# Another order of the score masks, the half angles and ScalarE's feed-forward steps in a state-space block

## The chip, the cores and the metric

The kernel runs on 1 core of one Trainium2 chip. The metric is the device time of one execution in microseconds: the median of 3 runs is 567.1 us (566.43 to 567.71). A core has a matrix engine (TensorE, "PE" in the rows, with its weight loads as "PEld"), a vector engine (VectorE, "DVE"), a scalar engine for activations (ScalarE, "ACT"), GpSimd ("POOL") and SyncE ("SP"), which here only issues DMAs. Each engine works through its own list of instructions in order; semaphores tie them together.

## The reference, cut to what matters

The input has 16 sequences of 512 tokens with 128 features. A layer norm comes first. Behind it stand two branches, which are multiplied: a block with a linear recurrence and a gated feed-forward, and a matrix product of tokens quantised to int8.

```python
xn = layernorm(x)
# block s: mixer on rmsnorm(xn)
z, xBC, dt_raw = split(rmsnorm(xn) @ in_proj_w.T)
u, B, C = split(silu(conv4(xBC)))              # B, C normalised per token
dt = softplus(dt_raw + dt_bias)                # one per head
S = 1 / (1 + dt**2 * A)
w = S * (w - dt * A * ys + dt * B * u); ys = ys + dt * w; o = ys . C   # per token
h = xn + ((o + D * u) * silu(z)) @ out_proj_w.T
s = h + (silu(hn @ gate_w.T) * (hn @ up_w.T)) @ down_w.T               # hn = rmsnorm(h)
# branch g: int8 tokens
g = silu(int8_matmul(round(xn / scale), weight_q) * scale * weight_scale + bias)
return x + s * g
```

## The kernel before

The recurrence is an oscillator with damping for each head and state. The kernel writes it as a rotation by an angle times a decay, so that a sequence can be computed in chunks of 128 tokens: scores of queries against keys within a chunk, masked to be causal, times the tokens `u`, plus a term from the state that the chunks before left. The angle comes from an arctangent, its sums over time from a scan.

Sequences go in pairs (8 pairs, 1024 tokens each). `stage(k, par)` finishes pair k and prepares pair n = k + 1; in it stands, engine by engine, an order written out by hand. Stage -1 only prepares, stages 0 to 6 do both, stage 7 only finishes. Stages -1 and 0 stand alone, then a loop runs two stages a turn, then the last three stand alone. Stages 0 to 5 also normalise the input of pair k + 2.

The first part of a stage, as TensorE sees it: transposes of the next pair's tokens into W0, the projection of B and C into Y, of `dt` into W0 (`project_step`), the scores of the first sequence into W1 and W2 (`scores(k, 0)`), state terms, then outputs. `outputs_within(k, b, c_)` multiplies the masked scores `gs` with `uT` and writes one half of W0 for each c_ (two heads each); `outputs_from_state` adds the states' part; then come the second sequence's scores, the transposes of the quantised tokens, and the second sequence's outputs.

VectorE masks the scores (`mask_scores(k, b, c_)`, L995), makes `dt` with ScalarE (a first half that is capped, L1088; then exp and log on ScalarE; then L1097), adds up the chunk states (`advance_state`, L1002 and L1006), scans the decays (L1109), gates the outputs (`gate_outputs`, L1014 and L1019), and multiplies the half angle (L1115), from which ScalarE takes the arctangent (L845); VectorE turns that into turns (L1126), scans and rounds them, and ScalarE takes sines (L859 to L862).

The last part of a stage is the feed-forward in three gates, of 128, 128 and 96 features. `gate(f)` on ScalarE (L889) is the SiLU of the gate's product, in `sg`; VectorE multiplies it with the other product (`feed(f)`, L1073). TensorE waits for the SiLU of one gate ahead of the next products that need its PSUM tensor: `gate_up(k, W2, 0, 2)` waits for the second SiLU (`gsilu` 3k + 2), and the z projection of the next pair into W2 for the third (3k + 3). ScalarE has more to do in that part: the SiLU of `u` (`silu_u`), the scaling of the quantised branch (`scale_quantised`, L762), the normalisation of pair k + 2 (`normalise`, L776, eight instructions), the copy of `uT` (`evacuate_u`, L737), the own blocks of the queries (`place_own_queries`, L788).

Of the kernel before, what the change touches and what calls it, by code (L numbers as in the profile page):

```python
# [66 lines left out]
def build(nc, x, w_in, w_rep, w_gu, w_out, w_down, w_q, cols, rows, out):  # L67
# [3 lines left out]
    with ExitStack() as ctx:  # L71
# [129 lines left out]
        def c(k, n=1):  # L201
            return col[:, k:k + n]
# [188 lines left out]
        def _(pe):  # L391
# [18 lines left out]
            def project_step(nxt, b):  # L410
                return mm(W0[HL * b:HL * b + HL, 0:SEQ], wrep[:], xrT[:, nxt, b, TAPS - 1:], start=True, stop=True)
# [144 lines left out]
            def stage(k, par):  # L556
# [44 lines left out]
                if cur:  # L601
                    state_terms(k, 0, 0)
                    state_terms(k, 0, 1)
                    if has_n:
                        pe.wait_ge(dt_ready, n + 1)
                    else:
                        pe.wait_ge(s_ready, 2 * k)
                    outputs_within(k, 0, 0)
                    state_terms(k, 0, 2)
                    outputs_from_state(k, 0, 0)  # L610
                    outputs_within(k, 0, 1)
                    outputs_from_state(k, 0, 1)
                    scores(k, 1)
# [105 lines left out]
        def _(act):  # L719
# [76 lines left out]
            def stage(k, par):  # L796
# [11 lines left out]
                if has_n:  # L808
# [34 lines left out]
                    act.preload_act_table_set("trig_and_small")  # L843
                    act.wait_ge(atan_in, n + 1)
# [6 lines left out]
                    act.wait_ge(xqT_mm, n + 1)  # L851
                    A(xqT[:, nxt, :], Yb, ACT.Copy).then_inc(xqT_ready, 1)
# [48 lines left out]
                if has_n:  # L901
                    silu_u(1)
                if cur and has_norm(k):
                    normalise(k + 2, par)
                if cur:
                    gate(1)
                    scale_quantised(k, par, 1)
                if cur and has_n:
                    place_own_queries(n)
                if has_n:  # L910
                    if not cur:
                        act.wait_ge(z_mm, 2 * n + 1)
                        A(sz[:, 0, :], W2[:], ACT.Silu).then_inc(sz_ready, 1)
                    evacuate_u(n, 0, W1)
                if cur:
                    gate(2)
                if has_n:
                    evacuate_u(n, 1, W1 if cur else W2)
                    if cur:
                        act.wait_ge(z_mm, 2 * n + 1)  # L920
                        A(sz[:, 0, :], W2[:], ACT.Silu).then_inc(sz_ready, 1)
                    evacuate_keys(n, 0)
# [9 lines left out]
        def _(dve):  # L932
# [131 lines left out]
            def stage(k, par):  # L1064
# [12 lines left out]
                if has_n:  # L1077
# [10 lines left out]
                    V.tensor_scalar(dt[:], W0[:, 0:SEQ], c(C_DTB), 40.0, ALU.add, ALU.min).then_inc(sp_min, 1)  # L1088
                if cur:
                    mask_scores(k, 0, 0)  # L1090
                if has_n:
                    round_quantised(n)
                    if not cur:
                        token_stats(k + 2)

                    dve.wait_ge(sp_ln, n + 1)
                    V.scalar_tensor_tensor(dt[:], W0[:, 0:SEQ], c(C_DTB), dt[:], ALU.add, ALU.max).then_inc(dt_ready, 1)  # L1097
                    dve.wait_ge(ss_mm, n + 1)
                    V.tensor_scalar(bcs[:], Y[:, 0:BCW], 1e-19, None, ALU.max).then_inc(ss_guard, 1)
                if cur:  # L1100
                    mask_scores(k, 0, 1)
                    advance_state(k, 0, range(CB - 1))
# [7 lines left out]
                if cur:  # L1110
                    gate_outputs(k, par, 0)
                if has_n:
# [8 lines left out]
                if cur:  # L1121
                    mask_scores(k, 1, 0)
                    mask_scores(k, 1, 1)
# [140 lines left out]
```

## Time and profile before

| what | value |
|---|---|
| median of 3 runs | 567.1 us (566.43 to 567.71) |
| profiled execution, whole time | 566.45 us |
| its span, first to last instruction | 564.7 us |
| mean granted TensorE clock | 0.908 of full |
| busy: TensorE, VectorE, ScalarE, GpSimd | 447.3, 397.7, 353.3, 192.0 us |
| work of DMA queues (main queue) | 16.1% of 16 engines' span |

The page and the answers come from one profiled execution; their times are microseconds from its first instruction. A row of the timeline gives the start, the length, the engine, the line, the operation, the tiles that it writes and reads, its shape and a count of merged instructions; in brackets stands how long the engine had been idle before it and what ended that. Lengths of matmul groups are modelled to their ends. The granted clock is a share of full speed: 1.00 is 2.4 GHz and 0.50 is 1.2 GHz.

### The profile page before, as it was taken

How to read it: one execution, taken by the hardware profiler on the slowest of the kernel's cores; microseconds unless marked ns; L12 is line 12 of the kernel's file. 1: busy time of each engine (PE TensorE's matmuls, PEld its weight loads, DVE VectorE, ACT ScalarE, POOL GpSimd, SP SyncE). 2: the span in 40 equal slices, each digit the busy share in tenths (PEclk: the TensorE clock that was granted, in tenths of full speed). 3: DMA queues.
4: the chain of work that ended last, by engine and by line, in shares of the span. 5: the costliest groups of instructions: out<-in, count | busy, mean ns of one | idle time of the engine just before them, and what ended most of it. 6: DMA issues, size and time to landing. Idle time of an engine off the chain costs nothing. (4 is left out here: it accounts for less than half of the span.)

```text
span 564.7 us, 12102 instructions
## 1 busy us (share of the span) xinstructions
PE 447.3 (79%) x4784; PEld 292.7 (52%) x4784; DVE 397.7 (70%) x652; ACT 353.3 (63%) x681; POOL 192.0 (34%) x209
## 2 busy tenths in 40 slices
PE   0631879797988979887887988888897988898795
PEld 0210566364744657354753657445663657456654
DVE  5893788758894778838885679937886578954621
ACT  1772766866577666875568675776669575670251
POOL 5223410446106440437105460257204421073006
PEclk9966879988998979989898979989799989998999
DMA  6015000312022010312013010312002020212001
GB/s 191 3 37 117 3 1 9 79 32 75 4 56 62 20 59 2 80 39 78 3 40 77 20 58 2 80 38 74 4 20 62 2 76 2 51 30 77 2 0 37
DMA packets 34118, 24.05 MB, mean 43 GB/s; under 512 B 4625, under 2 KB 29457, under 8 KB 34065
## 3 DMA queue, kind: packets, MB, share of 16 engines
q1 hardware_dynamic: 34064, 23.28, 16.1%
q8 instruction: 40, 0.66, 0.5%
q14 instruction: 14, 0.11, 0.1%
HBM read 10.07 MB, written 4.19 MB: 25 GB/s over the span
## 5 line engine op out<-in xcount | busy, mean ns | idle before, releaser
L499 PE MATMUL W<-hnT,wgu 128*128 128x512 f32 (+1 forms) x192 | 100.6, 666 | 23.0 <-ACT sg L889 13.5
L364 POOL TENSOR_TENSOR ke<-kc,fac 128x1024 f32<-128x1024 f32 x8 | 15.4, 1928 | 188.8 <-DMA fac<-fx 188.8
L499 PEld LDWEIGHTS W<-hnT,wgu 128*128 128x128 f32 (+1 forms) x192 | 35.0, 195 | 72.9 <-issue 36.6
L464 PE MATMUL W<-gs,uT 128*64 128x128 f32 x512 | 47.7, 345 | 28.5 <-DVE dt L1097 16.0
L1073 DVE TENSOR_TENSOR ff<-sg,W 128x1024 f32<-128x1024 f32 (+1 forms) x23 | 28.0, 1217 | 59.1 <-ACT sg L889 34.4
L396 PE MATMUL W<-xrT,win 128*128 128x512 f32 x128 | 62.2, 610 | 2.9 <-DVE u L986 2.9
L986 DVE SCALAR_TENSOR_TENSOR u<-W,col,u 128x1018 f32<-128x1018 f32 (+2 forms) x48 | 60.7, 1278 | 1.1
L464 PEld LDWEIGHTS W<-gs,uT 128*64 128x64 f32 x512 | 37.8, 175 | 34.3 <-issue 20.6
L522 PE MATMUL W<-wd,ff 128*128 128x128 f32 (+1 forms) x384 | 44.4, 275 | 0.1
L522 PEld LDWEIGHTS W<-wd,ff 128*128 128x128 f32 (+1 forms) x384 | 43.7, 191 | 1.4 <-DVE ff L1188 1.0
L995 DVE TENSOR_TENSOR gs<-W,row 128x1024 f32<-128x1024 f32 x32 | 38.2, 1218 | 3.8 <-PE W L436 3.8
L384 POOL TENSOR_TENSOR g<-g,h 128x512 f32<-128x512 f32 x16 | 21.3, 1330 | 50.7 <-ACT g L927 43.3
L474 PE MATMUL W<-q,sbd 128*128 128x128 f32 x192 | 36.8, 340 | 0.2
L374 POOL TENSOR_TENSOR g<-g,row 128x1024 f32<-128x1024 f32 x8 | 18.8, 2348 | 50.8 <-ACT g L762 50.8
L474 PEld LDWEIGHTS W<-q,sbd 128*128 128x128 f32 x192 | 30.2, 235 | 6.0 <-issue 4.6
L396 PEld LDWEIGHTS W<-xrT,win 128*128 128x128 f32 x128 | 22.1, 192 | 20.8 <-issue 17.2
L743 ACT ACTIVATE hn<-h 128x128 f32<-128x128 f32 x64 | 18.8, 295 | 21.3 <-DVE h L1027 21.3
L1014 DVE SCALAR_TENSOR_TENSOR u<-u,col,W 128x512 f32<-128x512 f32 x32 | 23.9, 746 | 10.7 <-PE W L474 10.5
L436 PE MATMUL W<-qc,kc 32*32 32x128 f32 x2048 | 30.5, 278 | 0.0
L1033 DVE TENSOR_TENSOR h<-W,h 128x512 f32<-128x512 f32 x16 | 11.0, 685 | 27.2 <-PE W L522 27.2
L417 PE MATMUL W<-row,u 128*128 128x128 f32 x128 | 18.2, 292 | 13.6 <-ACT u L893 13.6
L436 PEld LDWEIGHTS W<-qc,kc 32*32 32x32 f32 x2048 | 24.5, 103 | 8.5 <-issue 5.7
(156 smaller groups left out, 985.9 us busy)
## 6 DMA issues: line engine op xcount, KB each, us to landing
xa<-in_x SPq DMA_DIRECT2D x8, 512.0 KB, 3.8
kc<-kx SPq DMA_DIRECT2D x32, 128.0 KB, 2.4
qd<-qx SPq DMA_DIRECT2D x32, 128.0 KB, 2.4
xf<-in_x SPq DMA_DIRECT2D x8, 512.0 KB, 4.8
out<-res SPq DMA_DIRECT2D x16, 256.0 KB, 2.3
fac<-fx SPq DMA_DIRECT2D x32, 19.0 KB, 1.8
row<-in_rows SPq DMA_DIRECT2D x1, 384.0 KB, 4.4
wgu<-in_w_gu SPq DMA_DIRECT2D x1, 352.0 KB, 4.6
```

The costliest lines, as they stand in the source:

```text
L374: TT(g[:], g[:], row[:, R_WS, :].unsqueeze(1).broadcast_to([P, NT, P]), ALU.mult).then_inc(g_wscaled, 1)
L384: TT(g[:, cc], g[:, cc], h[:, cc], ALU.mult).then_inc(sg_done, 1)
L396: return mm(W[:, SEQ * b:SEQ * b + SEQ], w, xrT[:, par, b, TAPS - 1:], start=True, stop=True)
L436: i_ = mm(G[SUB * i:SUB * i + SUB, P * j:P * j + P], kc[r, CB * b + j, SUB * i:SUB * i + SUB], qc[r, CB * b + j, i, :], start=True, stop=True)
L464: mm(W0[DH * e:DH * e + DH, SEQ * c_ + P * j:SEQ * c_ + P * j + P], uT[:, CB * b + j, DH * hh:DH * hh + DH], gs[:, hh, P * j:P * j + P], s ...
L474: i_ = mm(W0[:, SEQ * c_ + P * j:SEQ * c_ + P * j + P], sbd[:, j - 1, P * c_:P * c_ + P], q0[:, CB * b + j, :], start=False, stop=True, sk ...
L499: return mm(W[0:w, SEQ * b:SEQ * b + SEQ], wgu[:, which, P * f:P * f + w], hnT[:, SEQ * b:SEQ * b + SEQ], start=True, stop=True)
L522: i_ = mm(W0[:, P * j:P * j + P], ff[0:w, f, P * j:P * j + P], wd[0:w, f, :], start=(f == 0), stop=(f == 2))
L986: V.scalar_tensor_tensor(uv, W[:].rearrange("p (b t) -> p b t", b=BP)[:, :, 0:SEQ - sh], c(C_CW + TAPS * c_ + i), uv, ALU.mult, ALU.add).t ...
L995: V.tensor_tensor(gs[:, 2 * c_:2 * c_ + 2, :].rearrange("p h (c t) -> p (h c) t", t=P), chunks((W1, W2)[c_][:]), mask, ALU.mult).then_inc( ...
L1014: V.scalar_tensor_tensor(u[:, par, c_, tt], u[:, par, c_, tt], c(C_D + c_), W0[:, SEQ * c_:SEQ * c_ + SEQ], ALU.mult, ALU.add).then_inc(sk ...
L1073: V.tensor_tensor(ff[0:w, f, :], sg[0:w, :], (W1, W0, W0)[f][0:w, :], ALU.mult).then_inc(ff_ready, 1)
```

## The change

The projection of `dt` goes into the second half of W0, and VectorE reads it there. On TensorE the first sequence's outputs of the first two heads stand ahead of the wait for `dt`; those of the other two stand behind that wait, and both ahead of the third state term. On VectorE both masks of the first sequence stand behind its scores, the rounding of the quantised tokens goes between the second and the third chunk state, and both masks of the second sequence stand ahead of the half angle. On ScalarE the copy of the quantised tokens goes ahead of the arctangent; in the feed-forward the second gate comes directly behind the SiLU of `u`, the first copy of `uT` behind it, the normalisation of pair k + 2 between the scaling of the second sequence and the third gate, and the own queries behind the second copy of `uT`. Stage -1 keeps its order; stage 7 keeps it but for TensorE's first outputs.

```diff
--- before.py
+++ after.py
@@ -408,7 +408,7 @@
                 i_.then_inc(sem, 1)
 
             def project_step(nxt, b):
-                return mm(W0[HL * b:HL * b + HL, 0:SEQ], wrep[:], xrT[:, nxt, b, TAPS - 1:], start=True, stop=True)
+                return mm(W0[HL * b:HL * b + HL, SEQ:], wrep[:], xrT[:, nxt, b, TAPS - 1:], start=True, stop=True)
 
             def u_to_tokens(half, n, par, W):
                 for j in range(CB):
@@ -601,14 +601,14 @@
                 if cur:
                     state_terms(k, 0, 0)
                     state_terms(k, 0, 1)
+                    if not has_n:
+                        pe.wait_ge(s_ready, 2 * k)
+                    outputs_within(k, 0, 0)
                     if has_n:
                         pe.wait_ge(dt_ready, n + 1)
-                    else:
-                        pe.wait_ge(s_ready, 2 * k)
-                    outputs_within(k, 0, 0)
+                    outputs_within(k, 0, 1)
                     state_terms(k, 0, 2)
                     outputs_from_state(k, 0, 0)
-                    outputs_within(k, 0, 1)
                     outputs_from_state(k, 0, 1)
                     scores(k, 1)
                 if has_n:
@@ -841,6 +841,9 @@
                             act.wait_ge(ss_ln, 4 * n + i)
                         A(bcs[:], bcs[:], fn, **arg).then_inc(ss_ln, 1)
                     act.preload_act_table_set("trig_and_small")
+                    if cur:
+                        act.wait_ge(xqT_mm, n + 1)
+                        A(xqT[:, nxt, :], Yb, ACT.Copy).then_inc(xqT_ready, 1)
                     act.wait_ge(atan_in, n + 1)
                     A(sr[:], sr[:], ACT.Arctan).then_inc(atan, 1)
 
@@ -848,8 +851,8 @@
                     A(lam[:], sr[:], ACT.Sin, scale=2.0).then_inc(lam_ready, 1)
                     if not cur:
                         last_tap(n, 1, nxt)
-                    act.wait_ge(xqT_mm, n + 1)
-                    A(xqT[:, nxt, :], Yb, ACT.Copy).then_inc(xqT_ready, 1)
+                        act.wait_ge(xqT_mm, n + 1)
+                        A(xqT[:, nxt, :], Yb, ACT.Copy).then_inc(xqT_ready, 1)
                 if cur:
                     evacuate_keys(k, 1)
                 if not has_n:
@@ -900,23 +903,24 @@
                     scale_quantised(k, par, 0)
                 if has_n:
                     silu_u(1)
+                if cur:
+                    gate(1)
+                if cur and has_n:
+                    evacuate_u(n, 0, W1)
+                if cur:
+                    scale_quantised(k, par, 1)
                 if cur and has_norm(k):
                     normalise(k + 2, par)
                 if cur:
-                    gate(1)
-                    scale_quantised(k, par, 1)
-                if cur and has_n:
-                    place_own_queries(n)
+                    gate(2)
                 if has_n:
                     if not cur:
                         act.wait_ge(z_mm, 2 * n + 1)
                         A(sz[:, 0, :], W2[:], ACT.Silu).then_inc(sz_ready, 1)
-                    evacuate_u(n, 0, W1)
-                if cur:
-                    gate(2)
-                if has_n:
+                        evacuate_u(n, 0, W1)
                     evacuate_u(n, 1, W1 if cur else W2)
                     if cur:
+                        place_own_queries(n)
                         act.wait_ge(z_mm, 2 * n + 1)
                         A(sz[:, 0, :], W2[:], ACT.Silu).then_inc(sz_ready, 1)
                     evacuate_keys(n, 0)
@@ -1085,21 +1089,24 @@
                     if not cur:
                         scale_later_weights()
                     dve.wait_ge(dt_mm, n + 1)
-                    V.tensor_scalar(dt[:], W0[:, 0:SEQ], c(C_DTB), 40.0, ALU.add, ALU.min).then_inc(sp_min, 1)
+                    V.tensor_scalar(dt[:], W0[:, SEQ:], c(C_DTB), 40.0, ALU.add, ALU.min).then_inc(sp_min, 1)
                 if cur:
                     mask_scores(k, 0, 0)
-                if has_n:
-                    round_quantised(n)
+                    mask_scores(k, 0, 1)
+                if has_n:
                     if not cur:
+                        round_quantised(n)
                         token_stats(k + 2)
 
                     dve.wait_ge(sp_ln, n + 1)
-                    V.scalar_tensor_tensor(dt[:], W0[:, 0:SEQ], c(C_DTB), dt[:], ALU.add, ALU.max).then_inc(dt_ready, 1)
+                    V.scalar_tensor_tensor(dt[:], W0[:, SEQ:], c(C_DTB), dt[:], ALU.add, ALU.max).then_inc(dt_ready, 1)
                     dve.wait_ge(ss_mm, n + 1)
                     V.tensor_scalar(bcs[:], Y[:, 0:BCW], 1e-19, None, ALU.max).then_inc(ss_guard, 1)
                 if cur:
-                    mask_scores(k, 0, 1)
-                    advance_state(k, 0, range(CB - 1))
+                    advance_state(k, 0, range(2))
+                    if has_n:
+                        round_quantised(n)
+                    advance_state(k, 0, (2,))
                 if has_n and not cur:
                     convolve(n, nxt, 0, W1)
                 if has_n:
@@ -1109,6 +1116,8 @@
                     V.tensor_tensor_scan(big[:], reset[:], lg[:], 0.0, ALU.mult, ALU.add).then_inc(big_ready, 1)
                 if cur:
                     gate_outputs(k, par, 0)
+                    mask_scores(k, 1, 0)
+                    mask_scores(k, 1, 1)
                 if has_n:
 
                     dve.wait_ge(sr_steps, 3 * n + 3)
@@ -1118,9 +1127,6 @@
                     dve.wait_ge(ss_ln, 4 * n + 4)
                     reused(dve, rep_mm, 2 * n)
                     V.tensor_tensor(bcn[:], bc[:], bcs[:], ALU.mult).then_inc(bcn_ready, 1)
-                if cur:
-                    mask_scores(k, 1, 0)
-                    mask_scores(k, 1, 1)
                 if has_n:
                     dve.wait_ge(atan, n + 1)
                     V.tensor_scalar(lg[:], sr[:], 2.0 / TWO_PI, None, ALU.mult).then_inc(turns, 1)
```

## Rows read from the trace of the kernel before

**Rows 1.** The page: busy time, share of the span and instructions of each engine.

```profile
PE 447.3 (79%) x4784; PEld 292.7 (52%) x4784; DVE 397.7 (70%) x652; ACT 353.3 (63%) x681; POOL 192.0 (34%) x209
```

**Rows 2.** Windows: us; busy us (instructions) by engine; granted clock; DMA share, GB/s.

```profile
245.00:310.00 65.00, 55.45 (x599) 35.90 (x598) 47.73 (x78) 44.64 (x88) 23.18 (x25) 0.92 0.17 43
...
266.90:272.90 6.00, 5.65 (x46) 4.63 (x46) 5.20 (x8) 5.76 (x10) 1.46 (x2) 0.50 0.01 3
...
277.72:280.35 2.63, 2.63 (x36) 2.12 (x36) 2.60 (x3) 1.31 (x2) 0.00 (x0) 1.00 0.00 0
...
307.20:310.50 3.30, 3.30 (x5) 1.01 (x5) 0.95 (x1) 2.56 (x5) 2.44 (x2) 0.50 0.53 159
```

**Rows 3.** Sums of waits: who waited for whom; us in total, times, longest.

```profile
PE W L464 <- DVE dt L1097: 16.0, 7, 2.4
...
PE W L499 <- ACT sg L889: 13.5, 7, 2.2
...
PE W L464 <- DVE gs L995: 12.6, 9, 1.5
```

**Rows 4.** Timeline of VectorE, first part of one stage.

```profile
263.41 1.22 DVE L995 TENSOR_TENSOR gs<-W,row 128x1024 f32<-128x1024 f32 x1 [0.33 <-PE W L436]
264.55 0.68 DVE L976 TENSOR_SCALAR xq<-hn 128x1024 bf16<-128x1024 f32 x1
265.95 0.75 DVE L1097 SCALAR_TENSOR_TENSOR dt<-W,col,dt 128x512 f32<-128x512 f32 x1 [0.72 <-ACT dt L822]
...
269.67 0.48 DVE L1006 SCALAR_TENSOR_TENSOR sbd<-sbd,fac,X 128x256 f32<-128x256 f32 x1 [0.56 <-PE X L449]
...
273.99 0.75 DVE L1014 SCALAR_TENSOR_TENSOR u<-u,col,W 128x512 f32<-128x512 f32 x1 [0.92 <-PE W L474]
...
275.45 0.74 DVE L1115 SCALAR_TENSOR_TENSOR sr<-dt,omega,sr 128x512 f32<-128x512 f32 x1
...
276.44 2.35 DVE L995 TENSOR_TENSOR gs<-W,row 128x1024 f32<-128x1024 f32 x2
278.71 0.42 DVE L1126 TENSOR_SCALAR lg<-sr 128x512 f32<-128x512 f32 x1
```

**Rows 5.** Timeline of ScalarE, the same stretch.

```profile
276.23 0.63 ACT L845 ACTIVATE sr<-sr 128x512 f32<-128x512 f32 x1 [3.08 <-DVE sr L1115]
...
277.42 1.00 ACT L852 ACTIVATE xqT<-Y 128x1024 bf16<-128x1024 bf16 x1
```

**Rows 6.** Timeline of TensorE's matmuls, the same stretch.

```profile
264.76 0.30 PE L449 MATMUL X<-uT,keT 128*32 128x64 f32 x2 [0.34 <-issue]
266.83 1.97 PE L464 MATMUL W<-gs,uT 128*64 128x128 f32 x16 [1.77 <-DVE dt L1097]
...
273.88 1.91 PE L436 MATMUL W<-qc,kc 32*32 32x128 f32 x128
...
277.72 1.09 PE L464 MATMUL W<-gs,uT 128*64 128x128 f32 x16 [1.38 <-DVE gs L995]
```

**Rows 7.** Timeline of ScalarE, feed-forward part of the stage before.

```profile
237.63 3.17 ACT L776 ACTIVATE xn<-xa,st 128x128 f32<-128x128 f32 x8
240.71 1.00 ACT L889 ACTIVATE sg<-W 128x1024 f32<-128x1024 f32 x1
241.62 1.11 ACT L762 ACTIVATE g<-Y,xscl 128x128 f32<-128x128 f32 x4
...
243.56 1.02 ACT L737 ACTIVATE uT<-W 128x1024 f32<-128x1024 f32 x1
```

**Rows 8.** Timeline of TensorE's matmuls, the same feed-forward part.

```profile
238.51 1.04 PE L417 MATMUL W<-row,u 128*128 128x128 f32 x8
241.77 5.37 PE L499 MATMUL W<-hnT,wgu 128*96 128x512 f32 x8 [2.22 <-ACT sg L889]
...
247.85 1.88 PE L396 MATMUL W<-xrT,win 128*128 128x512 f32 x4
```

**Rows 9.** Timeline of TensorE's matmuls, the stage without a normalisation.

```profile
499.29 3.67 PE L499 MATMUL W<-hnT,wgu 128*96 128x512 f32 x8 [0.24 <-ACT sg L889]
```

## The prediction

> **What bounds the kernel now.** I read the page first, then the windows, then the sums of waits, then the timeline of one stage engine by engine. On the page TensorE is busy 79% of the span, VectorE 70%, ScalarE 63% [rows 1]. No engine is full, so the order of the work sets the time. A stage takes about 65 us, and in it TensorE is granted 0.92 of its clock on average [rows 2], so a part of its busy time is work at the lower level. The finer windows show where: 0.50 (1.2 of 2.4 GHz) for 6.0 us behind the wait for `dt`, and 0.50 for 3.3 us behind the wait for the second gate's SiLU [rows 2]. The sums of waits give those two, 16.0 us in 7 times and 13.5 us in 7 times [rows 3], and beside them the wait for the masks, 12.6 us in 9 times, longest 1.5 us [rows 3], behind which the clock stays at 1.00 [rows 2]. So in each stage TensorE loses the wait itself and then half of what it does while the clock is low. Part 1 below is worked out in the stage whose scores are masked at 263.41, part 2 in the feed-forward that ends the stage before it (its low stretch is shown one stage later, from 307.20 on).
>
> **Part 1: score masks, `dt` in the other half of W0, half angles later.** Today TensorE has its state terms done at 265.06 and waits 1.77 us for `dt` [rows 6], because the projection of `dt` lies in the half of W0 into which the first outputs go. With the projection in the other half, the first outputs need only the first mask, which ends at 264.63 [rows 4]; they start at 265.1, when the state terms are done. The second mask now follows the first: 264.6 to 265.8, before the 265.95 at which VectorE takes up `dt` [rows 4]. It fills the 0.72 us that VectorE idles there together with the 0.68 us of rounding [rows 4] that moves away. So `dt` is ready at 266.7 as today, and the mask costs nothing there; without that cover it would cost its 1.2 us.
> At full clock sixteen of the output matmuls take 1.09 us [rows 6], so the first outputs end at 266.2, and TensorE waits some 0.6 us for `dt` instead of 1.77. I expect the clock to stay up. Then the 5.65 us of work in the low stretch [rows 2] shrink by half, 2.8 us; with the wait that goes (1.77) and about 1.0 us of short waits that stay, the second sequence's scores come 3.6 us earlier than 273.88 [rows 6], at 270.3, and end at 272.2.
> VectorE gains less, and VectorE then decides. Its idle times there are 0.72 before `dt`, 0.56 before the third state, 0.92 before the second output [rows 4]. The first is filled as said (0.15 left); the rounding, 0.68 us, moves in front of the third state and hides the second; the third goes because TensorE is early. That makes it 2.05 us ahead when it comes to the second sequence's masks, and scores are there. These masks (2.35 us) now precede the half angle (275.45 today) [rows 4]: ScalarE's arctangent, released at 276.23 [rows 5], stays where it is: 275.45 - 2.05 + 2.35 = 275.75, later by 0.3. But what VectorE does with the arctangent waited until 278.71 because of the masks [rows 4]; it now follows at once, near 277.0, with 0.3 us of waiting left. The turn chain, on which the sines, keys and queries hang, comes 2.20 - 0.15 - 0.30 = 1.75 us earlier.
> The copy of the quantised tokens, 1.00 us [rows 5], moves into the 3.08 us in which ScalarE waits for the half angle [rows 5]: it costs nothing. What is queued behind the later arctangent on ScalarE is the copy of the second sequence's keys; it lands about 278.2 and TensorE waits about 1.0 us for it, yet sooner than today.
> New stall: the second sequence's first outputs now wait for their mask from about 272.7 to 274.5, 1.8 us, where it was 1.38 [rows 6]. If the clock falls behind it, TensorE is late for the third state term, and of the 1.75 some 1.5 remain. Upper bound: in the longest case the `dt` wait is 2.4 [rows 3], 0.6 more than here; I allow half of that, 2.05. Lower bound: the clock falls as today behind the remaining short waits; outputs and state work then reach VectorE about 0.6 late, 1.1. I take 1.7, near the row of the stage that I worked out. Seven stages have a next pair to project: 7 x 1.7 = 11.9 us.
>
> **Part 2: ScalarE's order in the feed-forward.** Today the normalisation of pair k+2, 3.17 us, stands in front of the second gate's SiLU, which comes at 240.71 [rows 7]; TensorE ends its transposes at 239.55 and waits 2.22 us, and its next eight matmuls take 5.37 us at low clock [rows 8]. In the stage that has no normalisation the same eight take 3.67 us after a wait of 0.24 [rows 9]. So, with the normalisation moved, TensorE goes on at 239.8 (1.97 earlier), does the eight in 3.67 (1.70 less), and ends the next transposes at 244.3.
> ScalarE then sets the third gate: SiLU to 239.7, copy of `uT` 1.02, scaling 1.11, normalisation 3.17 [rows 7], so the third SiLU runs from 245.0 to 246.05. The z projection waits for it: it starts at 246.1 instead of 247.85 [rows 8], 1.75 us earlier, behind a new idle time of 1.8 us. If the clock falls there, the 3.30 us at 0.50 behind today's wait [rows 2] are the price: half of it, 1.65, and 0.1 remains of 1.75, because TensorE alone sets the way from the z projection to the stage's end.
> Whether 1.8 us bring the clock down is the open point. The rows: idle 1.38 with 1.00 behind it; idle 1.77 and 2.22 with 0.50 behind them [rows 2, 6, 8]. So 1.8 lies at the short end of those that did. I take four stages of six as falling and two as not: 2 x 1.75 + 4 x 0.1 = 3.9 us. (Six stages have a normalisation; in the seventh the wait is 0.24 already, and nothing is gained.)
> On this the Trainium skill, "TensorE: Matmul & The Clock Gate", Part 1 (The HAM clock gate), says that the default state is throttled, that activity releases it, and that the gate's watch doesn't reset when a kernel starts, so that the place of the change varies. By it the same idle time can bring the clock down in one stage and not in the next; the sum would be that of rival A or of rival B by mere chance. No row here shows one idle time with both ends.
> Costs at nothing: placing the own queries, moved behind the copy of `uT`, is needed by the next stage's scores over 10 us later; the load of the next tokens, which SyncE starts when the normalisation is done, starts 4 us later, and VectorE first reads it in the next stage.
>
> **The sum.** 11.9 + 3.9 = 15.8 us off the profiled execution's 566.45 us (span 564.7 and 1.75 around it) gives 550.65; the median of the runs is 567.1, 0.65 above it, so 551.3.
>
> **Rivals.**
> A: the clock falls behind neither new wait. 7 x 1.9 + 6 x 1.75 = 23.8: 543.3 us; with the bound 2.05 for part 1, 542.2. For it: 1.5 us of waiting for masks never brought it down; against it: 1.77 did.
> B: the clock falls behind both in every stage: 7 x 1.5 + 6 x 0.1 = 11.1, so 556.0 us. Chance bears on it as on A.
> C: the clock falls behind the short waits for `dt` too: 7 x 1.1 + 0.6 = 8.3, so 558.8 us.
> D, slower: the half angle behind the masks. If TensorE's second scores don't come earlier (a conflict in W0, or another wait in front), masks run 275.8 to 278.15 and the half angle ends at 278.85, 2.65 us later than today; VectorE gets the arctangent at 279.5 instead of 278.71 [rows 4], 0.8 late in each of seven stages, 5.6, of which part 2 gives back 0.6: 572.1 us. It decides from the point at which the second scores gain less than 0.8 us; I forecast 3.6.
> E, no change: those scores gain just about those 0.8 us, so that part 1 ends at zero and the clock falls behind the third gate: 566.5 us. It is also what comes of it if the change only swaps one wait for another of its size.
>
> **How the numbers follow.** Forecast 0.55, A 0.15, B 0.12, C 0.10, E 0.03, D 0.05. The range, 542 to 559, reaches from A with its bound to C. About 0.2% is what a measurement of this kernel can tell from no change. Faster by more than that: 0.55 + 0.15 + 0.12 + 0.10 = 0.92; same 0.03; slower 0.05.
>
> **What would show it.** TensorE's wait for `dt` before the outputs falls from 2.3 us on average to under 1; the windows behind it read 1.00; the idle time before the second sequence's outputs grows to 1.8 us; the second-gate wait is 0.3 us and its eight matmuls take 3.7; a wait of about 1.8 us for the third SiLU stands before the z projection, with 0.50 behind it in most stages; the arctangent follows the copy of the quantised tokens. If the stage still takes 65 us although those waits are gone, VectorE's half-angle chain or the z wait has taken their place, and part 1 or part 2 is wrong by its own sum.

## The result, and the profile after

The changed kernel takes 538.2 us (median of 4 runs, 537.28 to 540.74) against 567.4 us: 0.949 of the time before, 95% interval 0.946 to 0.953. The forecast was 551.3, the range 542 to 559. The direction was right and the time lies below the range. The profiled execution took 537.68 us with a span of 535.9, so 28.8 us less than the one before.

The page first, the line of [rows 1]:

```profile
PE 423.3 (79%) x4784; PEld 274.8 (51%) x4784; DVE 397.8 (74%) x652; ACT 352.8 (66%) x681; POOL 196.5 (37%) x209
```

TensorE, which does the same matmuls, is busy 24 us less; VectorE and ScalarE are busy as long as before. So what went is low clock and waits. Windows of the changed kernel, columns as in [rows 2]: the stage that answers to the one in [rows 2]; the first sequence's outputs, which ran at 0.50 before; the second sequence's outputs in that stage; and the time behind the third gate's SiLU in the stage before and in this one.

```profile
245.62:306.22 60.60, 53.02 (x598) 34.64 (x599) 46.58 (x75) 44.57 (x88) 22.79 (x25) 0.97 0.18 46
255.10:258.20 3.10, 2.97 (x36) 2.44 (x36) 2.97 (x6) 2.97 (x5) 0.00 (x0) 1.00 0.00 0
...
263.80:266.30 2.50, 2.50 (x20) 1.84 (x18) 2.10 (x5) 1.73 (x3) 0.00 (x0) 0.50 0.00 0
235.91:239.30 3.39, 3.39 (x19) 2.38 (x20) 3.02 (x4) 3.17 (x4) 0.85 (x1) 1.00 0.54 160
297.60:301.00 3.40, 3.40 (x19) 2.39 (x20) 2.96 (x4) 3.18 (x5) 0.82 (x1) 1.00 0.51 154
```

The stage takes 60.6 us at a mean clock of 0.97, where it had about 65 at 0.92. The first outputs now run at 1.00, and so does what follows the new wait for the third gate, in all six stages that have it. In this stage the clock falls once, behind the masks of the second sequence. Sums of waits, to be held against [rows 3]:

```profile
PE W L464 <- DVE gs L999: 16.2, 15, 2.0
...
PE W L396 <- ACT sg L892: 8.1, 6, 1.3
...
PE W L464 <- DVE dt L1102: 6.9, 7, 1.4
```

The wait for `dt` is down from 16.0 to 6.9 us, the one for the second gate from 13.5 to 1.9, and in its place stand 8.1 us for the third gate, about 1.35 each time, where the prediction had 1.8. TensorE in the first part of that stage, as in [rows 6]:

```profile
252.91 1.09 PE L464 MATMUL W<-gs,uT 128*64 128x128 f32 x16 [0.25 <-DVE gs L999]
255.08 1.09 PE L464 MATMUL W<-gs,uT 128*64 128x128 f32 x16 [1.07 <-DVE dt L1102]
...
258.35 1.90 PE L436 MATMUL W<-qc,kc 32*32 32x128 f32 x128
...
262.77 1.81 PE L464 MATMUL W<-gs,uT 128*64 128x128 f32 x16 [1.96 <-DVE gs L999]
```

The second scores begin 12.7 us after the stage's first transposes (245.62), before 16.5 (257.39 to 273.88): 3.8 us earlier, with 3.6 forecast. The same stretch with all engines, reduced to the copy of the quantised tokens, the masks, the half angle, the arctangent and what VectorE does with it, as in [rows 4, 5]:

```profile
261.41 1.02 ACT L846 ACTIVATE xqT<-Y 128x1024 bf16<-128x1024 bf16 x1
261.50 2.35 DVE L999 TENSOR_TENSOR gs<-W,row 128x1024 f32<-128x1024 f32 x2
...
263.76 0.74 DVE L1124 SCALAR_TENSOR_TENSOR sr<-dt,omega,sr 128x512 f32<-128x512 f32 x1
...
264.54 0.63 ACT L848 ACTIVATE sr<-sr 128x512 f32<-128x512 f32 x1 [2.11 <-DVE sr L1124]
265.20 0.43 DVE L1132 TENSOR_SCALAR lg<-sr 128x512 f32<-128x512 f32 x1 [0.36 <-ACT sr L848]
```

The copy stands ahead of the arctangent, the arctangent waits 2.11 us for the half angle, and VectorE idles 0.36 us for the arctangent (0.3 forecast). The feed-forward, all engines, as in [rows 7, 8]:

```profile
228.93 1.02 ACT L892 ACTIVATE sg<-W 128x1024 f32<-128x1024 f32 x1 [0.98 <-PE W L499]
229.85 1.02 ACT L737 ACTIVATE uT<-W 128x1024 f32<-128x1024 f32 x1
...
230.01 3.67 PE L499 MATMUL W<-hnT,wgu 128*96 128x512 f32 x8 [0.24 <-ACT sg L892]
...
230.76 1.14 ACT L762 ACTIVATE g<-Y,xscl 128x128 f32<-128x128 f32 x4
...
231.75 3.19 ACT L776 ACTIVATE xn<-xa,st 128x128 f32<-128x128 f32 x8
...
234.83 1.02 ACT L892 ACTIVATE sg<-W 96x1024 f32<-96x1024 f32 x1
...
235.91 1.98 PE L396 MATMUL W<-xrT,win 128*128 128x512 f32 x4 [1.35 <-ACT sg L892]
```

TensorE goes on 0.24 us after its transposes, and its eight matmuls take 3.67 us. ScalarE's rows from 228.93 to 234.83 are the sum that the prediction made; the section on the prediction comes back to them.

Where the 28.8 us lie, from the profiled executions: from a stage's first transposes (L567) to the first transposes of `u` (L417), seven stages took 46.3 to 46.9 us before and 44.2 to 44.9 after, together 14.5 us less (2.06 a stage); from there to the down projection (L522), six stages took 11.5 and now 9.4 to 9.5, together 12.2 us less (2.03 a stage); from the down projection of stage 6 to the end, 58.84 became 56.42, 2.4 us less. The sum is 29.1; the first of these stages begins 0.2 later.

### The profile page after: what moved, and what is told of

It reads as the page before. It is cut to its first block and busy times, and to the rows that moved or that the text cites. A ratio compares the mean times of both kernels' runs of the same rounds, so it can differ in the third digit from the quotient of the medians.

```text
span 535.9 us, 12102 instructions
## 1 busy us (share of the span) xinstructions
PE 423.3 (79%) x4784; PEld 274.8 (51%) x4784; DVE 397.8 (74%) x652; ACT 352.8 (66%) x681; POOL 196.5 (37%) x209
## 5 line engine op out<-in xcount | busy, mean ns | idle before, releaser
L499 PE MATMUL W<-hnT,wgu 128*128 128x512 f32 (+1 forms) x192 | 90.9, 610 | 11.1 <-DVE u L990 7.3
L499 PEld LDWEIGHTS W<-hnT,wgu 128*128 128x128 f32 (+1 forms) x192 | 32.3, 181 | 54.1 <-issue 28.2
L464 PE MATMUL W<-gs,uT 128*64 128x128 f32 x512 | 37.2, 290 | 23.2 <-DVE gs L999 16.2
L522 PE MATMUL W<-wd,ff 128*128 128x128 f32 (+1 forms) x384 | 44.4, 275 | 0.1
L522 PEld LDWEIGHTS W<-wd,ff 128*128 128x128 f32 (+1 forms) x384 | 43.7, 191 | 1.4 <-DVE ff L1194 1.0
L464 PEld LDWEIGHTS W<-gs,uT 128*64 128x64 f32 x512 | 29.4, 143 | 29.2 <-issue 13.1
L436 PE MATMUL W<-qc,kc 32*32 32x128 f32 x2048 | 31.6, 278 | 1.3 <-issue 1.3
L474 PE MATMUL W<-q,sbd 128*128 128x128 f32 x192 | 29.5, 291 | 0.8
L892 ACT ACTIVATE sg<-W 128x1024 f32<-128x1024 f32 (+1 forms) x24 | 24.6, 1023 | 8.4 <-PE W L499 7.9
L417 PE MATMUL W<-row,u 128*128 128x128 f32 x128 | 18.2, 292 | 13.7 <-ACT u L896 13.7
L417 PEld LDWEIGHTS W<-row,u 128*128 128x128 f32 x128 | 16.4, 152 | 22.8 <-ACT u L896 15.2
```

Of the source, the lines that this page charges most:

```text
L417: i_ = transpose(W[:, DI * j + P * c_:DI * j + P * c_ + P], u[:, par, c_, t0:t0 + P], ident)
L436: i_ = mm(G[SUB * i:SUB * i + SUB, P * j:P * j + P], kc[r, CB * b + j, SUB * i:SUB * i + SUB], qc[r, CB * b + j, i, :], start=True, stop=True)
L464: mm(W0[DH * e:DH * e + DH, SEQ * c_ + P * j:SEQ * c_ + P * j + P], uT[:, CB * b + j, DH * hh:DH * hh + DH], gs[:, hh, P * j:P * j + P], s ...
L474: i_ = mm(W0[:, SEQ * c_ + P * j:SEQ * c_ + P * j + P], sbd[:, j - 1, P * c_:P * c_ + P], q0[:, CB * b + j, :], start=False, stop=True, sk ...
L499: return mm(W[0:w, SEQ * b:SEQ * b + SEQ], wgu[:, which, P * f:P * f + w], hnT[:, SEQ * b:SEQ * b + SEQ], start=True, stop=True)
L522: i_ = mm(W0[:, P * j:P * j + P], ff[0:w, f, P * j:P * j + P], wd[0:w, f, :], start=(f == 0), stop=(f == 2))
```

## The experiments

Each run is timed beside the kernel before on the same chip. The ratio is to that; "at 567.4" is the ratio times 567.4 us, so that the runs can be set beside the changed kernel (0.949, 538.6).

| run | median, us | ratio, 95% interval | at 567.4 |
|---|---|---|---|
| e1, without the feed-forward's order | 545.2 | 0.963 (0.960 to 0.965) | 546.1 |
| e2, the feed-forward's order alone | 557.3 | 0.984 (0.981 to 0.987) | 558.3 |
| e3, half angle ahead of the masks | 546.4 | 0.964 (0.960 to 0.969) | 547.2 |
| e4, copy behind the sine | 566.7 | 1.000 (0.999 to 1.002) | 567.6 |
| e5, last stage as before | 540.4 | 0.954 (0.952 to 0.956) | 541.2 |
| e6, `dt` in the first half of W0 | 548.0 | 0.968 (0.963 to 0.973) | 549.4 |
| e7, third gate 0.26 later | 540.1 | 0.953 (0.950 to 0.957) | 541.0 |
| e8, third gate 0.5 later | 540.5 | 0.953 (0.949 to 0.957) | 540.5 |
| e9, third gate 1.0 later | 545.6 | 0.963 (0.959 to 0.968) | 546.5 |
| e10, products later | 537.0 | 0.947 (0.943 to 0.952) | 537.5 |
| e11, normalisation behind the third gate | 527.9 | 0.933 (0.928 to 0.937) | 529.3 |
| e12, e10 and e11 | 526.3 | 0.928 (0.924 to 0.932) | 526.3 |
| e13, the copy alone, in the kernel before | 567.2 | 1.000 (0.997 to 1.002) | 567.1 |

**The two parts apart.** In e1 ScalarE's feed-forward order is put back in the changed kernel; in e2 that order alone goes into the kernel before.

```diff
 # e1, against the changed kernel
+                if cur and has_norm(k):
+                    normalise(k + 2, par)
                 if cur:
                     gate(1)
-                if cur and has_n:
-                    evacuate_u(n, 0, W1)
-                if cur:
                     scale_quantised(k, par, 1)
-                if cur and has_norm(k):
-                    normalise(k + 2, par)
+                if cur and has_n:
+                    place_own_queries(n)
...
```

> The changed kernel with ScalarE's feed-forward order of before; the first part of the change stays. Theory (the two parts add up, each with the clock behind its own wait): the six stages with a normalisation give back the 2.03 us that each gained from the transposes of the first half of u to the down projection, so 538.2 + 12.2 = 550.4 us, and the wait of about 2.2 us for the second gate with 0.50 behind it is back. Rival (the prediction's size for the feed-forward was right and the first part is worth far more): 538.2 + 3.9 = 542.1 us.

> The kernel of before with ScalarE's new feed-forward order alone. Theory: 567.4 - 12.2 = 555.2 us, the z projection waits about 1.35 us for the third gate and the clock stays at 1.00 behind it. Rival, the prediction's size: 567.4 - 3.9 = 563.5 us, with 0.50 behind that wait in most stages.

The first part alone takes off 21 us, the feed-forward alone 9; together 30 where the change takes off 28.8, so they add up to within the intervals. e1 comes out at 546.1, between theory and rival, and its profile shows the clock as the reason. In e1 the second-gate wait is back in six stages; windows of that wait and of the matmuls behind it in two of them:

```profile
234.99:237.20 2.21, 0.00 (x1) 0.00 (x0) 0.00 (x0) 2.21 (x6) 0.53 (x1) 1.00 0.00 0
237.60:240.90 3.30, 3.30 (x5) 1.12 (x4) 1.22 (x1) 2.69 (x6) 2.57 (x2) 0.50 0.53 158
298.24:300.45 2.21, 0.00 (x0) 0.00 (x0) 0.02 (x1) 2.21 (x6) 0.49 (x1) 1.00 0.00 0
300.50:304.10 3.60, 3.60 (x10) 1.45 (x11) 1.16 (x1) 3.60 (x7) 2.53 (x2) 1.00 0.51 150
```

The wait is 2.21 us in both (the fence's first and third rows), and in one 0.50 follows, in the other 1.00. Four of the six stages are like the first, and there the way from the transposes of `u` to the down projection is 11.5 us; in the two that keep the clock it is 9.8. (The profiled execution is the longest of e1's four, 548.1 us; the mean clock of the others is higher.) In e2 the z projection waits 1.35 us in each of the six stages and the clock stays up in all; its stages are as long from the transposes of `u` to the down projection as in the changed kernel, but its first parts are 0.9 us longer in sum than before the change (0.8 less to 0.8 more each) and its end 1.0, which takes part of the 12.2 us away.

**The wait for the third gate, made longer.** A copy on ScalarE between the normalisation and the third gate lets the z projection wait longer; its target is dead there, and it adds only time.

```diff
                     normalise(k + 2, par)
+                    A(eq[:, 0:448], ones[:, 0:448], ACT.Copy)       # e8; e7: 0:192
                 if cur:
                     gate(2)
```

> The changed kernel with a copy of 128x192 constants on ScalarE between the normalisation and the third gate in six stages, so that the z projection waits 1.34 + 0.28 = about 1.6 us. Its target is a tensor that is dead there. Theory (a wait of this length lets the clock fall in some stages and not in others, by where it lies): between 538.2 + 6 x 0.28 = 539.9 us, none falling, and 539.9 + 6 x 1.65 = 549.8, all; nearer the first, 541. Rival (a fixed edge between 1.45 and 1.77, all or none): one of the two ends.

> As the run with the small copy, with 128x448 constants: the wait becomes 1.34 + 0.48 = about 1.8 us, which is what the prediction took it for. The prediction's step (the clock falls in four stages of six): 538.2 + 6 x 0.48 + 4 x 1.65 = 547.7 us. Rival (at 1.8 it holds as at 1.34): 541.1 us.

> As the run with the small copy, with two copies of 128x512 constants: the wait becomes about 2.4 us. Theory: the clock falls in most or all of the six stages, 538.2 + 6 x 1.1 + 6 x 1.65 = 554.7 us. Rival (the clock has no part in it, only the wait counts): 544.8 us.

The sums of waits of e8 and e9, and windows of the matmuls behind one such wait in e8 and behind two in e9:

```profile
PE W L396 <- ACT sg L892: 10.9, 6, 1.8
```

```profile
PE W L396 <- ACT sg L892: 14.3, 6, 2.4
```

```profile
300.55:303.90 3.35, 3.35 (x19) 2.34 (x20) 2.97 (x4) 3.13 (x4) 0.34 (x1) 1.00 0.49 148
```

```profile
239.75:243.10 3.35, 3.35 (x18) 2.34 (x19) 3.02 (x4) 3.13 (x4) 0.00 (x0) 1.00 0.39 117
303.10:306.40 3.30, 3.30 (x10) 1.93 (x9) 2.15 (x4) 2.08 (x4) 0.00 (x0) 0.50 0.07 20
```

In e8 the wait is the 1.8 us that the prediction had worked out, and the clock fell behind it in none of six stages: 540.5 and not 547.7. At 2.4 us it fell in two of six, and e9 is at 546.5, between the waits alone (544.8) and these with two falls (548.1). In e7, at 1.6, none. The counts are those of the one profiled execution of each run. What a fall costs is near the 1.65 us forecast: in e9 the two stages with one take 12.2 and 11.9 us from the transposes of `u` to the down projection, the other four 10.5. So the prediction's step is refuted at its own length, and the length alone doesn't say it: before the change 2.22 brought the clock down [rows 2, 8], here 2.4 did in two stages and not in four.

**`dt` back in the first half of W0.** All of the first sequence's outputs then wait for it; the orders of VectorE and ScalarE stay.

```diff
 # the projection; VectorE's two reads of it change in the same way
-                return mm(W0[HL * b:HL * b + HL, SEQ:], wrep[:], xrT[:, nxt, b, TAPS - 1:], start=True, stop=True)
+                return mm(W0[HL * b:HL * b + HL, 0:SEQ], wrep[:], xrT[:, nxt, b, TAPS - 1:], start=True, stop=True)
...
-                    if not has_n:
+                    if has_n:
+                        pe.wait_ge(dt_ready, n + 1)
+                    else:
                         pe.wait_ge(s_ready, 2 * k)
                     outputs_within(k, 0, 0)
-                    if has_n:
-                        pe.wait_ge(dt_ready, n + 1)
                     outputs_within(k, 0, 1)
```

> The changed kernel with the projection of dt back in the first half of W0, so that all of the first sequence's outputs wait for dt; VectorE's and ScalarE's new orders stay. Theory: TensorE's wait of about 2.2 us is back with 0.50 behind it, the second scores come 3.5 us later and VectorE gets its masks about 2.3 us later, 7 x 2.3 = 16: 554 us. Rival: VectorE's new order alone brings most of it, at most 0.6 us a stage are lost: 542 us.

Measured 549.4, 11 us more than the change, between the two and nearer the theory. The wait and what it does to VectorE, from the sums of waits and from the timeline of one stage:

```profile
PE W L464 <- DVE dt L1102: 15.9, 7, 2.4
```

```profile
261.42 2.55 PE L464 MATMUL W<-gs,uT 128*64 128x128 f32 x32 [1.86 <-DVE dt L1102]
```

```profile
264.41 0.48 DVE L1010 SCALAR_TENSOR_TENSOR sbd<-sbd,fac,X 128x256 f32<-128x256 f32 x1 [1.25 <-PE X L449]
```

TensorE again waits 2.3 us on average, and the clock falls to 0.50 behind this wait in all seven stages; VectorE then idles 1.25 us before the third state, and the masks of the second sequence come later. So the half of W0 is worth about 1.5 us in each of seven stages, most of the first part's 2.06.

**The half angle ahead of the masks.**

```diff
                 if cur:
                     gate_outputs(k, par, 0)
-                    mask_scores(k, 1, 0)
-                    mask_scores(k, 1, 1)
...
+                if cur:
+                    mask_scores(k, 1, 0)
+                    mask_scores(k, 1, 1)
                 if has_n:
                     dve.wait_ge(atan, n + 1)
```

> The changed kernel with the half angle and the scaling of B and C ahead of the second sequence's masks, as before. Theory: TensorE's wait for the first of these masks grows by 1.1 us to about 3, the clock falls behind it in every stage, and TensorE reaches the output projection about 1.4 us later, 7 x 1.4 = 10: 548 us. Rival (VectorE's turn chain decides, and the arctangent was needlessly delayed): 0.25 us less in each stage, 536.5 us.

547.2, as the theory has it: 8.6 us more. TensorE's wait for the masks grows, in the sums of waits, from 16.2 us and at most 2.0 to

```profile
PE W L464 <- DVE gs L999: 21.3, 14, 2.9
```

and the clock fell behind it in five of the seven stages of that profile, the shortest of e3's five executions. In the last two stages, where it held, the first part took 44.1 and 44.5 us, 0.2 less each than in the changed kernel; in the five others it took 1.0 to 2.0 us more. So the half angle's place ahead of the masks costs through the clock; where the clock holds, the rival's small gain is what shows.

**The copy of the quantised tokens behind the sine.** The prediction put this step at nothing.

```diff
                     act.preload_act_table_set("trig_and_small")
-                    if cur:
-                        act.wait_ge(xqT_mm, n + 1)
-                        A(xqT[:, nxt, :], Yb, ACT.Copy).then_inc(xqT_ready, 1)
                     act.wait_ge(atan_in, n + 1)
...
                     if not cur:
                         last_tap(n, 1, nxt)
-                        act.wait_ge(xqT_mm, n + 1)
-                        A(xqT[:, nxt, :], Yb, ACT.Copy).then_inc(xqT_ready, 1)
+                    act.wait_ge(xqT_mm, n + 1)
+                    A(xqT[:, nxt, :], Yb, ACT.Copy).then_inc(xqT_ready, 1)
```

> The changed kernel with the copy of the quantised tokens behind the arctangent and the sine, as before. Theory: TensorE's transposes of the keys wait for that copy, the copy of the keys comes 1.0 us later, and TensorE's state terms with it: 7 x 0.9 = 6, 544 us. Rival (that stretch is hidden behind VectorE's turn chain): 538.2 us.

Both were far off: 567.6, the whole gain of the change is lost. The chain in one stage of e4, ScalarE first, then TensorE, then TensorE's clock, then VectorE:

```profile
275.73 0.63 ACT L845 ACTIVATE sr<-sr 128x512 f32<-128x512 f32 x1 [3.14 <-DVE sr L1121]
...
276.93 1.00 ACT L852 ACTIVATE xqT<-Y 128x1024 bf16<-128x1024 bf16 x1
```

```profile
277.99 1.12 PE L422 MATMUL Y<-row,ke 128*128 128x128 f32 x4 [2.93 <-ACT xqT L852]
```

```profile
278.10:282.50 4.40, 4.40 (x40) 3.57 (x41) 1.93 (x4) 3.23 (x5) 0.00 (x0) 0.50 0.00 0
```

```profile
281.66 0.42 DVE L1003 COPY sbd<-X 128x256 f32<-128x256 f32 x1 [2.39 <-PE X L449]
...
284.40 0.48 DVE L1007 SCALAR_TENSOR_TENSOR sbd<-sbd,fac,X 128x256 f32<-128x256 f32 x1 [1.79 <-PE X L449]
```

The copy comes behind an arctangent that waits for the half angle, which now stands behind the masks. TensorE's transposes of the keys write where the quantised tokens lie, so they wait 2.93 us for the copy; the clock is at 0.50 for what follows, the output projection among it; and VectorE, which is done with the turns by then, waits 2.39 and 1.79 us for TensorE's state terms. Over the seven stages it is 4 us each. That the total comes out at the old time is chance: in e4 the first parts take 1.6 to 2.1 us more than before the change, while the feed-forward keeps its whole gain.

Open was then whether the copy's place is worth time by itself. In e13 the same lines are moved in the kernel before, and nothing else.

> The kernel of before with the copy of the quantised tokens ahead of the arctangent, and nothing else of the change. The run with the copy put back cost 28 us, so the copy's place is worth as much as the whole change. Theory (a condition, no gain by itself: before, this copy ended at 278.42 and the transposes of the keys that follow it on TensorE were issued behind outputs that ended at 278.8): no change, 567 us to within 1. Rival (the copy's place brings time by itself, in any order of the masks): up to 1 us in each of seven stages, 560 us.

No change, 1.000 (0.997 to 1.002). Before the change the copy ended at 278.42 [rows 5], while TensorE was busy until 278.81 with the outputs ahead of those transposes [rows 6]. It is a condition: in the changed order the copy must not stand behind the arctangent. That it is the half angle's new place that makes it one is read from the chain above; no run moves these two alone.

**The last stage.** TensorE's order of before in stage 7 alone (the second half of the first sequence's outputs behind the state's part of the first half).

```diff
                     if has_n:
                         pe.wait_ge(dt_ready, n + 1)
-                    outputs_within(k, 0, 1)
+                        outputs_within(k, 0, 1)
                     state_terms(k, 0, 2)
                     outputs_from_state(k, 0, 0)
+                    if not has_n:
+                        outputs_within(k, 0, 1)
```

> The changed kernel, but in the last stage alone TensorE keeps the order of before: the second half of the first sequence's outputs behind the state's part of the first half. Theory: this order is where the last stage's 2.4 us came from, which the prediction had at zero, because two short waits follow each other there and the clock falls behind them: 538.2 + 2.4 = 540.6 us. Rival: the last stage gained because it begins with the clock in another place: 538.2 us.

541.2 with an interval of 539.9 to 542.6, against 538.6 (536.5 to 540.7): as the theory has it, though the intervals overlap. The profiles are clearer; TensorE in the last stage, first of the changed kernel, then of e5:

```profile
490.00 2.13 PE L464 MATMUL W<-gs,uT 128*64 128x128 f32 x32 [1.12 <-DVE gs L999]
492.07 0.32 PE L449 MATMUL X<-uT,keT 128*32 128x64 f32 x8
492.32 1.90 PE L474 MATMUL W<-q,sbd 128*128 128x128 f32 x12
```

```profile
493.68 0.39 PE L449 MATMUL X<-uT,keT 128*32 128x64 f32 x8 [0.56 <-DVE sbd L1012]
494.00 1.65 PE L474 MATMUL W<-q,sbd 128*128 128x128 f32 x6
495.58 1.86 PE L464 MATMUL W<-gs,uT 128*64 128x128 f32 x16
```

With both halves of the outputs in one go, TensorE has one wait there and no second one for VectorE's second state. In e5 the second wait, 0.56 us, is back, the matmuls behind it take 1.65 and 1.86 us, at a clock of 0.50 from 493.9 to 497.1, where the changed kernel does twelve in 1.90, and from the down projection of stage 6 to the end it takes 2.3 us more than the changed kernel. The kernel before has the same there, behind waits of 1.12 and 0.85 us:

```profile
518.80:522.10 3.30, 3.30 (x23) 2.75 (x22) 1.83 (x3) 0.00 (x0) 0.00 (x0) 0.50 0.49 137
```

All profiles together leave little of the rival, that the stage merely begins with the clock in another place. In the four with the old order (before, e2, e5, e13) the clock falls within 21 us of that down projection and the way to the end is 58.7 to 59.9 us; in the eleven with the new one it holds for 27 us and the way is 55.2 to 57.0. In e2 the two short waits alone left the clock up; it fell behind the next wait for masks, of 1.48 us.

**What else can be had.** In e11 the normalisation goes behind the third gate; in e10 the first sequence's products with the gate z go behind the half angle, into VectorE's wait for the arctangent; e12 has both.

```diff
 # e11
-                if cur and has_norm(k):
-                    normalise(k + 2, par)
                 if cur:
                     gate(2)
+                if cur and has_norm(k):
+                    normalise(k + 2, par)
 # e10, on VectorE (parts: 0 the sums, 1 the products)
                 if cur:
-                    gate_outputs(k, par, 0)
+                    gate_outputs(k, par, 0, (0,))
                     mask_scores(k, 1, 0)
                     mask_scores(k, 1, 1)
...
+                if cur:
+                    gate_outputs(k, par, 0, (1,))
```

> The changed kernel with the normalisation behind the third gate instead of ahead of it. Theory: the 1.34 us for which the z projection waits go in six stages, 538.2 - 8.0 = 530.2 us. Rival: ScalarE, which has no idle time from the second gate on, then holds back the copies that TensorE needs, and nothing is gained: 538.2 us.

> The changed kernel; on VectorE the products with the gate z of the first sequence go from in front of the second sequence's masks to behind the half angle, where VectorE waits for the arctangent. Theory (VectorE decides there, and TensorE waits 1.3 to 2.0 us for the masks): the wait for the masks nearly goes, the clock stays up in all stages, and VectorE fills 0.36 us a stage: 538.2 - 3 = 535 us. Rival: the first output projection, which needs these products, becomes late instead: 538.2 or more.

> The changed kernel with both later moves: the normalisation behind the third gate, and the first sequence's products with the gate z behind the half angle. Theory (they lie in different parts of the stage and add up): the 527.9 us of the first less the 1 us of the second, 527 us. Rival (with the z projection no longer waiting, ScalarE's end of the stage takes over and the second move is lost or more): 528 us or above.

e11 takes off 9 us, where the theory has 8 for the wait: the wait for the third gate is gone and ScalarE had the room. e10 is not to be told from the changed kernel (0.943 to 0.952 against 0.946 to 0.953): TensorE's waits for the masks shrink (10.2 us in its sums of waits instead of 16.2) and the clock falls behind none of them in its profile, but the seven first parts together take 311.1 us where the changed kernel has 311.8. e12, 526.3 us or 0.928 of the time before, beats both kernels; it is not to be told from e11.

## Why the prediction was right or wrong

**Right: the order of things.** The second scores 3.8 us earlier (3.6 forecast), VectorE deciding the first part, 0.36 us of waiting for the arctangent (0.3), a wait of TensorE for the copy of the second sequence's keys (0.8 to 1.0 us in the five stages where the clock held, 1.0 forecast), the eight matmuls in 3.67, the third gate's wait in place of the second's. Rival D, the half angle behind the masks, doesn't happen, because TensorE's scores do come early; e4 shows what it looks like when something on that path is late.

**Wrong: the clock behind the third gate, and the length of the wait there, 8.3 of the 13 us.** The step is "I take four stages of six as falling". It fell in none, and four falls at the prediction's 1.65 us are 6.6. The other 1.7 go with the length: the wait is 1.35 and not 1.8, and a stage gained 2.03 instead of 1.75. The prediction summed ScalarE's rows end to end, SiLU 1.0, copy 1.02, scaling 1.11, normalisation 3.17, 6.3 us from gate to gate. In the feed-forward rows above the third SiLU starts 5.90 us after the second, since each row begins about 0.1 us before the one ahead of it ends (229.85 against 228.93 + 1.02). The Trainium skill, "ScalarE: Activation LUTs", section "What ACT_TABLE_LOAD costs", says that back-to-back activations overlap by about 93 ns; the trace agrees with 0.10 us behind single activations and 0.15 at most, and the rows before show it too: 241.62 follows on 240.71 + 1.00 [rows 7]. The larger part is the rule of lengths, drawn from waits of 1.77 and 2.22 us behind which the clock always fell: e8 has the predicted 1.8 and holds in six of six, e1 has 2.21 with both outcomes. Behind the third gate rival A, with its chance of 0.15, is what happened; behind the masks the clock fell in two of seven stages.

**Wrong by a size: the first part, 2.06 instead of 1.7 a stage, 2.6 us.** The 1.7 lay below the 1.75 of the stage worked out because a late TensorE was allowed for. That stage has the shortest wait for `dt` before the change, 1.77 us where the other six have 2.33 to 2.41, and the bound that allowed for those, 2.05, is what came out; how much of the difference these waits make, no run takes apart. A fall of the clock behind the masks costs about what was forecast (0.25): the worked stage takes 44.69 us with one, and 44.35 in e1, where it has none. It came in two of seven stages, which gained 1.6 and 1.9; the others gained 1.8 to 2.6.

**Wrong: the last stage, 2.4 instead of 0.** The prediction counted seven stages for part 1 and said nothing of stage 7, where it took TensorE's new order for free. e5 puts it there: in the kernel before the clock fell behind two short waits with matmuls between them, and the new order leaves one of them.

**Right in effect, wrong in reason: the copy at nothing.** By itself it is worth nothing (e13). But the prediction read its 3.08 us slot as cover only; that TensorE's key transposes wait for this copy, and that it would now come 4 us late without the move (e4), was not in it. The range took 542.2 as its low end from the bounds of parts 1 and 2; with the last stage in it, it would have reached 539.8; the 1.7 for the third gate's shorter wait make up what remains to the 538.2 measured.

**Open.** Why one idle time brings the clock down and another of the same length doesn't is not shown by these runs. The Trainium skill, "TensorE: Matmul & The Clock Gate", Part 1 (The HAM clock gate), has it that the gate's watch does not reset when a kernel starts, so that the point at which the clock changes varies; e1 fits with that, and no run here tests it.

## What to carry to other kernels

A wait on TensorE costs itself and often the clock behind it, so undoing a wait can pay twice; but the length of a new wait doesn't tell whether the clock falls behind it, and a forecast must keep both ends. When a chain is put later (here the half angle), look at what else sits behind it on each engine: one copy left behind the arctangent costs as much as the whole change gains. Sums along one engine are made from start to start, not from row lengths.

## What the hardware showed that was not expected

The clock's fall is no matter of length alone. TensorE ahead of the second sequence's outputs in two stages of the changed kernel, and windows of what follows:

```profile
141.03 1.09 PE L464 MATMUL W<-gs,uT 128*64 128x128 f32 x16 [1.97 <-DVE gs L999]
```

```profile
201.19 1.67 PE L464 MATMUL W<-gs,uT 128*64 128x128 f32 x16 [1.31 <-DVE gs L999]
```

```profile
141.02:144.00 2.98, 2.71 (x36) 2.13 (x36) 2.59 (x5) 1.17 (x3) 0.00 (x0) 1.00 0.00 0
201.60:204.90 3.30, 3.30 (x28) 2.64 (x25) 2.90 (x5) 1.75 (x3) 0.00 (x0) 0.50 0.00 0
```

An idle time of 1.97 us is followed by 1.00 in one stage, and one of 1.31 by 0.50 in another. In the same profile both lengths also come out the other way: 1.96 before 262.77 with 0.50 behind it, as shown above, and 1.31 before 323.25 with 1.00. In one kernel the outcome often repeats from stage to stage: none of six behind the third gate at 1.35, 1.6 and 1.8 us, all six of the stages before the change that waited 2.2 for the second gate; but it was four of six in e1 and two of six in e9.
